# The causal convolution as four accumulating TensorE products, with a new order of the work on every engine

### What does this kernel compute?

```python
h = layernorm(x) * (1 + ca) + sa
zxbcdt = h @ in_proj_w.T                      # 128 -> 256 (z) + 512 (xBC) + 32 (dt)
xp = pad(xBC, 3 steps ahead in time)
acc = conv_b
for k in range(4):
    acc = acc + xp[:, k:k + l, :] * conv_w[:, k]
xBC = silu(acc)
y = ssd_chunked(x * dt, A * dt, B, C)         # 32 heads of 8, state 128, chunks
y = layernorm(y) * ln_w * silu(z)
x = x + ga * (y @ out_proj_w.T)
```

### What does the change do?

- The weight of tap k times the projection's weights is made once (`w_taps`, 128 x 4 x 512): four products with a row of ones spread the taps over banks 2 to 5, and VectorE multiplies them with `w_in` in two instructions.
- The convolution is then four products per block that accumulate in PSUM, over `hT` shifted by one token each: 16 products of 128x128 by 128x256 per pair in place of 4. `hT` has two buffers with three tokens ahead, which ScalarE copies from the pair before.
- Silu reads the bank with its bias. The copy to `pre`, the last tap on ScalarE, the 12 taps per pair on VectorE and the halo copy are gone; there are four Silu instructions of 256 columns per pair in place of one of 1024.
- `xc` has three buffers in place of two, `z_gate` four; the projection of z goes to bank 0 in place of bank 1.
- Every piece of every engine has a place of its own in the order, in place of a start per pair or tile plus an offset. The fills and reads of the early score strips have separate places, and so have the attention's later strips and the pieces of output and experts' routing beside it.

```diff
 RING = 4
+XC = 3
 PROJ = 2 * DI + 2 * DS + NH
 TAPS = 4
 AH, AD = 16, 8
@@ -35,9 +36,10 @@
 QUADS = AH // HEADS
 UNITS = HALVES * QUADS
 
-EARLY_RUNS = ((120.7, 1), (121.7, 6), (123.0, 1), (125.4, 1), (126.7, 3), (139.5, 1), (140.7, 2), (141.7, 1),
-              (143.5, 1), (150.1, 1), (161.4, 4), (200.0, 2))
-EARLY_AT = [place for place, count in EARLY_RUNS for _ in range(count)]
+FILL_AT = (98.0, 99.9, 101.5, 102.1, 104.8, 105.0, 106.1, 107.2, 108.4, 109.5, 110.6, 112.9, 115.5, 116.7,
+           118.0, 120.1, 121.4, 121.6, 121.8, 122.5, 124.3, 125.5, 126.7, 128.3)
+READ_AT = (99.9, 101.2, 103.7, 104.8, 105.9, 107.1, 108.2, 109.3, 111.6, 114.2, 115.4, 116.5, 117.6, 118.8,
+           119.9, 121.0, 122.7, 123.9, 125.0, 126.6, 127.7, 128.8, 130.0, 131.1)
...
-    LEAD_AT = (-10.8, 31.4, 64.4, 95.7)
-    TILE_AT = (-2.7, 15.8, 32.2, 47.0, 64.8, 78.9, 96.3, 110.5)
-    TAIL_AT = (0.1, 32.5, 63.4, 95.7)
     DECAYS = 3
 
-    def run(leads=(), tiles=(), tails=(), early=()):
+    def run(pieces, early=()):
 
         todo = [(at, part, n) for n, (at, part) in enumerate(early)]
-        for steps, starts in ((leads, LEAD_AT), (tiles, TILE_AT), (tails, TAIL_AT)):
-
-            todo += [((at, *first)[-1 if n == 0 else 0] + start, part, n)
-                     for at, part, *first in steps for n, start in enumerate(starts)]
+        todo += [(at, part, n) for places, part in pieces for n, at in enumerate(places)]
         for _, part, of in sorted(todo, key=lambda entry: entry[0]):
             part(of)
 
-
-
-    LEAD_USES = ({"xn": -58.2, "bc": -53.9, "cs": -39.9}, {"dt": -56.8, "x": -52.7, "sums": -39.4, "z": -38.4})
-    TAIL_USES = ({"g": 29.8, "out": 31.3, "n2": 46.5, "qv": 49.9}, {"k": 50.6})
-    number = []
-    for in_lead, in_tail in zip(LEAD_USES, TAIL_USES):
-        order = [(at + LEAD_AT[u], use, u) for use, at in in_lead.items() for u in range(NS)]
-        order += [(at + TAIL_AT[u], use, u) for use, at in in_tail.items() for u in range(NS)]
-        number.append({(use, u): n for n, (_, use, u) in enumerate(sorted(order))})
+    USES_AT = (
+        {"xn": (5.8, 20.0, 30.3, 47.3),
+         "bc": (7.5, 21.7, 34.2, 58.1),
+         "z": (16.0, 28.6, 45.1, 64.2),
+         "cs": (17.8, 32.5, 50.3, 66.0),
+         "g": (55.5, 75.7, 90.9, 103.9),
+         "out": (62.6, 78.3, 93.2, 108.6),
+         "n2": (69.6, 84.6, 99.5, 117.1),
+         "qv": (72.6, 85.9, 100.8, 118.8)},
+        {"dt": (11.6, 21.3, 32.1, 49.9),
+         "x": (12.6, 25.1, 40.8, 51.2),
+         "sums": (18.2, 38.5, 45.9, 67.7),
+         "k": (73.2, 86.5, 101.7, 120.6)})
+    number = [{(use, u): n for n, (_, use, u) in enumerate(sorted((at, use, u) for use, places in uses.items()
+                                                                  for u, at in enumerate(places)))} for uses in USES_AT]
...
-    conv_w = sb("conv_w", [P, 4, TAPS])
+    conv_row = keep["seg_mix"][0:1, 0, :, :].rearrange("p r s -> p (r s)")
+    w_taps = sb("w_taps", [P, TAPS, 4 * P])
...
-    hT = sb("hT", [P, G * P])
+    hT_all = sb("hT", [P, 2, TAPS - 1 + G * P])
...
-    z_gate = sb("z_gate", [P, 2, G, DI])
+    z_gate = sb("z_gate", [P, NS, G, DI])
...
             sp.dma_start(dst, src).then_inc(mod_loaded, 16)
+        sp.dma_start(conv_row, w["conv_w"].rearrange("c k -> (c k)").unsqueeze(0)).then_inc(conv_row_loaded, 16)
         for dst, src in lead_loads:
...
+            if u > 1:
+                for at, use in ((1, "dt"), (0, "bc"), (1, "x"), (0, "z")):
+                    bank_filled(act, at, use, u - 2)
             if u:
-                for at, use in ((1, "dt"), (0, "bc"), (1, "x"), (1, "z")):
-                    bank_filled(act, at, use, u - 1)
+                bank_taken(act, 0, "xn", u - 1)
+                nc.scalar.copy(hT_all[:, u % 2, 0:TAPS - 1], hT_all[:, (u - 1) % 2, G * P:])
             bank_filled(act, 0, "xn", u)
-            A(hT[:], bank[:, 0, 0:G * P], ACT.Identity, scale=scale1[:, 0:1],
+            A(hT_of(u), bank[:, 0, 0:G * P], ACT.Identity, scale=scale1[:, 0:1],
               bias=shift1[:, 0:1]).then_inc(bank_read[0], 1)
...
-        def copy_channels(at, use, blocks):
-            def copy(u):
-                wait(act, halo_ready, u)
-                bank_filled(act, at, use, u)
-                nc.scalar.copy(pre[:, blocks, TAPS - 1:], bank[:, at, :].rearrange("p (n s) -> p n s", n=2))
-
-                act.wait_ge(conv_loaded, CONV_LOADED)
-                wait(act, xc_ready, u)
-                for j, n in enumerate(range(blocks.start, blocks.stop)):
-                    last = A(conv[:, n, :], bank[:, at, j * G * P:(j + 1) * G * P], ACT.Identity,
-                             scale=conv_w[:, n, TAPS - 1:TAPS], bias=conv_b[:, n:n + 1])
-                last.then_inc(bank_read[at], 1)
-            return copy
...
-            bank_filled(act, 1, "z", u)
-            wait(act, g_ready, G * (u - 1))
-            A(z_gate[:, u % 2, :, :].rearrange("p g c -> p (g c)"), bank[:, 1, :], ACT.Silu).then_inc(bank_read[1], 1)
-            wait(act, yoff_ready, G * (u - 1))
-            act.wait_ge(conv_ready, 4 * (u + 1))
-            A(xc[:, u % 2, :, :], conv[:], ACT.Silu).then_inc(xc_ready, 1)
+            act.wait_ge(conv_loaded, CONV_LOADED)
+            wait(act, yoff_ready, G * (u - XC + 1))
+            for at, use, first in ((0, "bc", 2), (1, "x", 0)):
+                bank_filled(act, at, use, u)
+                for j in range(2):
+                    last = A(xc[:, u % XC, first + j, :], bank[:, at, j * G * P:(j + 1) * G * P], ACT.Silu,
+                             bias=conv_b[:, first + j:first + j + 1])
+                last.then_inc(bank_read[at], 1)
+            bank_filled(act, 0, "z", u)
+            A(z_gate[:, u, :, :].rearrange("p g c -> p (g c)"), bank[:, 0, :], ACT.Silu).then_inc(bank_read[0], 1)
             nc.scalar.preload_act_table_set(LN_EXP_SET)
...
-        def tap(blocks, k):
-
-            at, use = (0, "bc") if blocks == (2, 3) else (1, "x")
-
-            def one(u):
-                for j, n in enumerate(blocks):
-                    taps = pre[:, n, k:k + G * P]
-                    if k == 0:
-                        bank_taken(dve, at, use, u)
-                    else:
-                        dve.wait_ge(tap_done, tap_count[u, n, k - 1])
-                    V.scalar_tensor_tensor(out=conv[:, n, :], in0=taps, scalar=conv_w[:, n, k:k + 1],
-                                           in1=conv[:, n, :], op0=ALU.mult, op1=ALU.add
-                                           ).then_inc(tap_done if k < TAPS - 2 else conv_ready, 1)
-                    if k < TAPS - 2:
-                        taps_so_far[0] += 1
-                        tap_count[u, n, k] = taps_so_far[0]
-            return one
-
-
-        taps_so_far, tap_count = [0], {}
-
-        def keep_halo(u):
-            dve.wait_ge(conv_ready, 4 * (u + 1))
-            V.tensor_copy(pre[:, :, 0:TAPS - 1], pre[:, :, G * P:G * P + TAPS - 1]).then_inc(halo_ready, 1)
+        def weigh_taps(blocks):
+            def weigh(u):
+                if u == 0:
+                    of = slice(blocks[0] * P, (blocks[1] + 1) * P)
+                    dve.wait_ge(lead_loaded, LEAD_LOADED)
+                    dve.wait_ge(taps_spread, TAPS)
+                    V.tensor_tensor(w_taps[:, :, of], bank[:, 2:2 + TAPS, of],
+                                    repeat(w_in[:, XBC0 + of.start:XBC0 + of.stop], TAPS), ALU.mult
+                                    ).then_inc(taps_ready, 1)
+            return weigh
...
+        pe.wait_ge(conv_row_loaded, 16)
+        pe.wait_ge(zeroed, 1)
+        of_taps = conv_row.rearrange("p (c k) -> p k c", k=TAPS)
+        for k in range(TAPS):
+            MM(bank[:, 2 + k, :], ones_row[:], of_taps[:, k, :], start=True, stop=True).then_inc(taps_spread, 1)
         pe.wait_ge(lead_loaded, LEAD_LOADED)
...
             def project(u):
                 bank_free(pe, at, use, u)
                 bank_taken(pe, 0, "xn", u)
+                if u == 0:
+                    pe.wait_ge(taps_ready, 1 + (at == 1))
                 for j, n in enumerate(blocks):
-                    last = MM(bank[:, at, j * G * P:(j + 1) * G * P], w_in[:, XBC0 + n * P:XBC0 + (n + 1) * P], hT[:],
-                              start=True, stop=True)
+                    for k in range(TAPS):
+                        last = MM(bank[:, at, j * G * P:(j + 1) * G * P], w_taps[:, k, n * P:(n + 1) * P],
+                                  hT_all[:, u % 2, k:k + G * P], start=(k == 0), stop=(k == TAPS - 1))
                 last.then_inc(bank_written[at], 1)
             return project
...
         def project_z(u):
-            bank_free(pe, 1, "z", u)
+            bank_free(pe, 0, "z", u)
             bank_taken(pe, 0, "xn", u)
             for b in range(G):
-                last = MM(bank[:, 1, b * DI:(b + 1) * DI], hT[:, b * P:(b + 1) * P], w_in[:, Z0:Z0 + DI],
```

(135 more changed lines are left out.)

27 lines of the change are left out of this document (12 added, 15 removed).

### What does the profiler show before the change?

The page is one execution under the profiler, slowest core; times in us unless marked ns, Lnnn a source line. Parts: engine busy times, 40 slices in busy tenths (PEclk is TensorE's granted clock), DMA queues, the critical chain, the costliest instruction groups (busy, mean ns, idle before and its releaser), DMA issues.

```text
span 289.7 us, 6534 instructions; the slowest of 8 cores (286.6 to 289.7 us)
## 1 busy us (share of the span) xinstructions
PE 232.8 (80%) x2512; PEld 147.3 (51%) x2512; DVE 225.5 (78%) x541; ACT 161.3 (56%) x293; POOL 61.6 (21%) x88
## 2 busy tenths in 40 slices
PE   1886699499877778746463899999999899999994
PEld 1555547385554445403120444444444437989993
DVE  1498887798999868799989979898898823458554
ACT  3565486138929762512310468989889795646210
POOL 9003537706644868200000000000000000000000
PEclk9987959658999998965755589999999999999999
DMA  5947210001001644111426760000000000000000
GB/s 109 231 122 117 57 14 3 2 0 16 5 0 12 160 109 122 34 29 25 107 70 127 216 224 2 3 3 0 2 2 0 2 2 0 2 1 1 20 0 18
DMA packets 26643, 14.28 MB, mean 49 GB/s; under 512 B 13332, under 2 KB 25236, under 8 KB 26228
## 3 DMA queue, kind: packets, MB, share of 16 engines
q1 hardware_dynamic: 26612, 13.86, 19.9%
HBM read 11.04 MB, written 3.60 MB: 51 GB/s over the span
## 4 chain that ended last, share of the span: by engine, by line
PE 48%; DVE 20%; issue 13%; POOL 9%; ACT 8%; DMA 1%; SPq 0%; DVEq 0%; POOLq 0%; ACTq 0%
PE bank L1465 9%; PE bank L1452 8%; DVE row_max L1603 8%; PE bank L1435 5%; PE bank L1481 4%; PE bank L1385 4%; POOL x_pad L638 4%; POOL x_to L648 3%; PE bank L964 2%; DVE row_max L1607 2%; ACT seg_mix L1552 2%; DVE conv L781 2%; DMA w_modT<-in_wmod 1%; PE bank L1039 1%; PE bank L1393 1%
## 5 line engine op out<-in xcount | busy, mean ns | idle before, releaser
L1552 ACT ACTIVATE seg_mix<-bank 128x1024 f32<-128x1024 f32 x64 | 62.5, 1025 | 25.1 <-PE bank L1435 24.8
L1607 DVE TENSOR_REDUCE row_max<-bank 128x1 f32<-128x512 f32 (+1 forms) x72 | 45.9, 683 | 4.5 <-PE bank L1385 4.2
L1385 PE MATMUL bank<-k,q 64*128 64x512 bf16 (+1 forms) x160 | 36.8, 420 | 12.2 <-DVE row_max L1603 11.4
L1452 PE MATMUL bank<-seg_mix,v 128*32 128x256 f32 x512 | 35.1, 393 | 0.0
L1603 DVE TENSOR_REDUCE row_max<-bank 128x2 f32<-128x1024 f32 (+1 forms) x28 | 32.4, 1214 | 0.4 <-PE bank L1385 0.4
L1435 PE MATMUL bank<-q,k 64*128 64x256 bf16 x256 | 28.3, 283 | 1.1 <-ACT seg_mix L1552 0.7
L781 DVE SCALAR_TENSOR_TENSOR conv<-pre,conv_w,conv 128x256 f32<-128x256 f32 x48 | 24.0, 558 | 1.5 <-ACT conv L486 1.5
L1385 PEld LDWEIGHTS bank<-k,q 64*128 64x128 bf16 x160 | 10.3, 105 | 26.8 <-DVE row_max L1603 19.5
L1684 DVE TENSOR_TENSOR seg_rhs<-seg_rhs,bank 128x512 f32<-128x512 f32 x16 | 11.0, 687 | 16.7 <-ACT seg_rhs L1537 15.3
L1537 ACT ACTIVATE seg_rhs<-bank 128x512 f32<-128x512 f32 x16 | 9.6, 597 | 23.5 <-PE bank L1465 23.4
L638 POOL TENSOR_TENSOR x_pad<-rows,dt 32x256 f32<-32x256 f32 x32 | 20.9, 653 | 2.0
(11 more groups left out here) (204 smaller groups left out, 447.0 us busy)
## 6 DMA issues: line engine op xcount, KB each, us to landing
k<-k_stack SPq DMA_DIRECT2D x3, 512.0 KB, 4.7
q<-q_stack SPq DMA_DIRECT2D x4, 256.0 KB, 4.3
x_pad<-in_w_T SPq DMA_DIRECT2D x1, 1024.0 KB, 8.1
xc<-in_w_T SPq DMA_DIRECT2D x1, 1024.0 KB, 11.1
x_to<-in_w_T SPq DMA_DIRECT2D x1, 1024.0 KB, 13.1
seg_rhs<-in_neg_delta SPq DMA_DIRECT2D x4, 192.0 KB
k_stack<-qk_part SPq DMA_DIRECT2D x4, 192.0 KB, 2.3
x_all<-in_u_own SPq DMA_DIRECT2D x1, 512.0 KB, 6.1
```

The costliest lines, as they stand in the source:

```text
L1385: last = MM(bank[:, bank_of[entry] + beside, i * (end - begin):(i + 1) * (end - begin)], q[half_rows(odd), pair, queries(of, slice(t * P, ...
L1452: last = MM(bank[32 * h:32 * h + 32, 6, 0:COLS], v_pad[:, kt, u % QUADS * HEADS + h, :], probs[:, n % RING, slot_of(h), :], start=(kt == 0 ...
L1552: A(probs[:, n % RING, :, :].rearrange("p h s -> p (h s)"), bank[:, 2 * (n % 2):2 * (n % 2) + 2, :].rearrange("p k s -> p (k s)"), ACT.Exp ...
L1607: V.tensor_reduce(row_max[:, of, r, t * HEADS + heads.start:t * HEADS + heads.stop:heads.step], frm.rearrange("p (h s) -> p h s", h=len(he ...
```

### What were the times without the change?

| what | us |
|---|---|
| time, median of 3 runs (290.48 to 292.51) | 292.06 |
| the profiled execution's own time | 291.5 |
| its span, slowest core (core 5) | 289.7 |
| VectorE busy in the span | 225.5 (78%) |
| TensorE matmuls busy | 232.8 (80%) |
| ScalarE busy | 161.3 (56%) |
| POOL busy | 61.6 (21%) |
| the 8 cores' spans | 286.6 to 289.7 |

### Faster or slower?

Run time went up by 1.4%.

The changed kernel took 295.44 us (median of 4 runs, 295.11 to 295.75) against 291.81 us before (median of 4, 290.48 to 292.51): a ratio of 1.0138, 95% interval 1.0103 to 1.0173, so it is 1.4% slower.

The account below looks back on a forecast made before the run. VectorE was taken to set most of the pace up to the last tile, the bound then moving to PE. Gains of 7 us in the tiles, 5 behind them and 1 in attention and experts sum to 13: 279 us, between 270 and 288.

Parts of the forecast that it names:

- the sum without this exception: Up to 122.5 us: PE's 92.3 us busy plus the added products gives 115 to 124, unless PE waits less and runs faster.
- VectorE sets most of the pace: In the tiles up to 122.5 us: VectorE is the main bound; removing 24.0 us of taps gives back 22 us.
- About 2 us for making the weights: VectorE's estimated cost of making the tap-scaled weights, set against the 24.0 us of taps removed.
- The 48 products: Convolution on PE: 12 more products per pair cost 32 us, or 23 at the best rate, moving the bound to PE.
- Most of it in the first lead: Tiles' gain of 7 us, mostly before the first tile, where pair 0's Silu no longer waits for the taps.
- 5 us of the 41.5: Behind the tiles, 122.5 to 164 us: the new order reads strips sooner, between the tail's pieces, saving 5 us.
- 1 us in the attention: New places of pieces in the attention and experts give 1 us.
- TensorE is so full that the added products push everything behind them: Rival: added products cost 32 us against 22 given back, ending 8 to 10 us later, at 301; slower by over 1%: 0.07.

### Why was the prediction wrong?

The prediction was 279 us (270 to 288) where 295.44 were measured. That the work goes from VectorE to TensorE was right, and so was that TensorE runs at the faster rate once it waits less: up to 122.5 us it is busy 105.83 us, under the 115 to 124 that the sum without this exception gave. What failed is above all what VectorE gives back, and after it a price that was left out.

**The main cause of the measured outcome.** The change takes 24.0 us off an engine where they are worth 9.0 us of the kernel's time, and puts work on TensorE that costs 11.7 us. The first number: with the 48 tap instructions left out of the kernel before, and nothing added in their place, it took 282.61 us, 0.9693 of its time. The second: with one product in place of four to spread the taps, and one in place of four per block, the changed kernel ran at 0.9739 of the time of before (0.9592 to 0.9886) in place of 1.0138; the two cuts made apart gave 5.4 and 7.1 us, which is the same sum within the intervals. By the intervals the first is known to 3 us either way and the second to 4; that the cost is the larger one is what the changed kernel itself shows, 1.0138 (1.0103 to 1.0173). No gain of the new order shows beside these: with both costs out the changed kernel is 2.6% faster than before, where leaving out the taps alone gives 3.1%. What the new order does is to make good a part of the loss, as the same convolution in the order of before took 303.5 us.

**"VectorE sets most of the pace" and gives back 22 us: this step failed.** It read a busy share, 30.57 of 32.5 us, as the bound. Leaving the taps out gave 9.0 us, and the traces show most of them at one place. From tile 1's scaling of the state to tile 2's it was 17.9 us and became 10.1 (POOL scales the state once per tile); the other six steps together did not shorten. There, TensorE had waited 3.75 us for VectorE to add a state that stood behind four taps, and had then run for 10.2 us at a granted clock of 0.50, the level of 1.2 GHz, what takes it 6.8 us at 1.00. Beside that, tile 0 came 2.1 us earlier; the rest of the taps ran beside the path. A busy share doesn't say what would follow if the engine were faster.

In the later tiles the step from one scaling to the next is about as long as POOL's own work for a tile. POOL's timeline of the changed kernel at tiles 4 to 7:

```profile
100.25 1.04 POOL L667 TENSOR_TENSOR state<-state,decays 128x256 f32<-128x256 f32 x1 [5.38 <-PE bank L1058]
101.26 0.62 POOL L644 TENSOR_TENSOR x_dt<-rows,dt 128x256 f32<-128x256 f32 x1
101.96 3.32 POOL L651 TENSOR_TENSOR x_pad<-rows,dt 32x256 f32<-32x256 f32 x4
105.36 0.63 POOL L656 TENSOR_TENSOR x_ds<-x_dt,decays 128x256 f32<-128x256 f32 x1
105.95 1.89 POOL L661 TENSOR_TENSOR x_to<-x_dt,decays 32x256 f32<-32x256 f32 x3
108.64 1.15 POOL L667 TENSOR_TENSOR state<-state,decays 128x256 f32<-128x256 f32 x1 [0.81 <-PE bank L1058]
...
117.55 0.63 POOL L667 TENSOR_TENSOR state<-state,decays 128x256 f32<-128x256 f32 x1 [0.81 <-PE bank L1058]
...
125.65 0.63 POOL L667 TENSOR_TENSOR state<-state,decays 128x256 f32<-128x256 f32 x1 [0.81 <-PE bank L1058]
```

From one scaling of the state to the next (100.25, 108.64, 117.55, 125.65) it is 8.1 to 8.9 us, POOL idle for 0.81 us of each while TensorE uses what it made. In the kernel before:

```profile
99.61 0.69 POOL L654 TENSOR_TENSOR state<-state,decays 128x256 f32<-128x256 f32 x1 [0.81 <-PE bank L1034]
...
109.41 0.75 POOL L654 TENSOR_TENSOR state<-state,decays 128x256 f32<-128x256 f32 x1 [3.01 <-PE bank L1034]
...
117.02 0.63 POOL L654 TENSOR_TENSOR state<-state,decays 128x256 f32<-128x256 f32 x1 [0.80 <-PE bank L1034]
```

The last three steps are 8.5, 9.8 and 7.6 us there, and 7.9, 9.6 and 8.1 without the taps: 25.9 and 25.5 us together, and 25.4 in the changed kernel. 24 us less work on VectorE don't shorten them. That POOL is what sets them is argued from its small idle time; no run made POOL faster, and the chain of the changed kernel that ended last does not pass it.

**"About 2 us for making the weights": this term was left short by the larger part.** It counted VectorE's two multiplications (2.36 us) and no price for the four products that spread the taps. They hold TensorE for 7.5 us at the very start, and pair 0's transposes, whose input is ready at 8.6 us, stand behind them until 14.6. Cut to one, they gave 5.4 us back at the end. By themselves they are the difference between slower and not slower: with that one cut the ratio was 0.9952.

**The 48 products.** Forecast were 23 to 32 us of TensorE; 64 products take 32.9 us where 16 took 10.8, so 22 were added, at the low end. What the end pays for them is 7.1 us: with one product in place of four per block the kernel gained no more. In that kernel TensorE waits for POOL and for ScalarE, whose Silus of B, C, x and z are one piece in its order; that these waits are why is read from its trace and was not tested. So this term was too dear by 8 us, against the 15 us that the prediction charged for it, and in part made good the others by luck. In the prediction's own terms, 22 - 15 + 5 + 1 = 13 us were to be gained; the runs give 9.0 - 7.1 - 5.4 + 0 + 0 = -3.5 us, and the kernel lost 4.0.

**"Most of it in the first lead".** The taps of pair 0 are gone from there, but the spread came in, twelve products more run at the start, and the time steps of pair 0 stand behind eight of them. Tile 0's first products start at 32.4 us where they started at 24.1, and its tokens are placed 16 us later. The order of the changed kernel has the first pieces at 5.8 us (`xn`) and 20.4 us (the turn of tile 0), and the chip ran them at 14.6 and 32.1: the places were laid out for a start that the chip doesn't have. Between tile 0 and the last it makes up 11 of the 16 us, most of it in the step from tile 1 to tile 2, which is 9.7 us in the changed kernel too. The step ahead of it grew from 8.3 to 16.5 us. Two times eight products of pair 2 stand in it, 3.62 us each; as the step is still 14.4 us (median core) with one product in place of four per block, most of its growth has another cause, which stays open.

**"5 us of the 41.5" behind the tiles, and 1 us in the attention: both were nothing.** From the last tile to the first exponential of the attention it is 41.2 us in place of 41.5, the median of 8 cores, and from there to the end 126.7 in place of 126.8. The strips were not read sooner. In both orders the first read has its place just behind the last tile's `y` on VectorE (99.9 behind 99.1 in the new one, 120.7 behind 119.9 in that of before), and in both it starts 1.8 us after TensorE begins the last tile's last tokens (127.9 after 126.1, and 122.5 after 120.7). VectorE is busy 40.26 of 41.5 us from 122.5 to 164 with the same reads, one after the other.

**The rival, "TensorE is so full that the added products push everything behind them", 301 us**, had the sign, and the mechanism up to tile 0 (27.30 of 27.9 us busy). Its sum charged 32 against 22; the runs have 11.7 against 9.0 or, in the new order, 7.6, and the loss was 4.0 us where it had 8 to 10.

### What carries over to other kernels?

Before work is moved off a busy engine, leave that work out and time it: 24 us of VectorE were worth 9 us here. Then look where in the trace the gain lies: here most of it was one step of the tiles, behind four of the 48 instructions, and a new place for those four would have been the cheaper thing to try (no run tried it). Price what prepares a change (here the spread of the weights, 7.5 us) as well as the change, and ask what stands behind it in the queue: the 5.4 us that were cut from it at this kernel's start came back whole at the end. In a fixed order, a piece that waits for several inputs (the Silu of the three projections) is a candidate to be split or to stand behind work that is already ready; this too was not tried.

### What did the runs show of the hardware?

The spread's product, 512 columns in float32, took 1.9 us (7.54 us for four), though only one row of weights is in use. The one that spreads the gates, also 512 columns, took 1.02 us at 27.7 us in the same kernel. The granted clock in the records was 1.00 over the stretch of the spread, from 7.2 to 14.7 us, so the records' clock doesn't explain the lower rate. The page "TensorE: Matmul & The Clock Gate" of the Trainium skill (Part 1) has the array at 1.2 GHz by default until activity releases it to 2.4. The durations agree with that, 1.9 against 1.02 us, while the granted clock of this trace doesn't show it. The kernel before has the same in its own products: the four of pair 0 took 3.76 us at 10.84 us, those of pair 2 took 1.89 at 46.27, both at a granted clock of 1.00. Later in the same kernel the granted clock does show it: 0.50 from 54.8 to 65.0 us, behind a wait of 3.75 us, on core 5, and 0.50 to 0.69 from 55 to 64.5 us on the 8 cores, where it is 1.00 in the same step of the kernel without the taps, whose TensorE had waited 0.2 us.

The page "Perfetto Trace Analysis" of the Trainium skill, in its opening note, calls matmul busy time a bad metric for how close a kernel is to roofline, because matmuls are pipelined. No run here tests that reason. As a price it was bad here too: taking 48 products out took 7.1 us off the time, where busy time had 22 us for them.
